# Third layer: ScalarE takes the absolute values from the source, and divides the input

**Trace summary.** One profiled execution on the slowest core, in us unless ns is written; L12 is line 12 of the kernel. 1 busy time (PEld: TensorE's weight loads), 2 busy tenths in 40 slices (PEclk: granted clock), 3 DMA queues, 4 the chain that ended last, 5 costly groups with the idle time before them and its releaser, 6 DMA issues.

```text
span 553.3 us, 7943 instructions
## 1 busy us (share of the span) xinstructions
PE 440.8 (80%) x1902; PEld 285.9 (52%) x1903; DVE 457.0 (83%) x788; ACT 233.3 (42%) x445; POOL 202.3 (37%) x228
## 2 busy tenths in 40 slices
PE   0778400699999999984386999996899999999984
PEld 0555300355665555652273767763456655656553
DVE  4999889399999999986766799778799979998963
ACT  5111511244454444433452445555358856623221
POOL 4532047577444444424717455567200010000000
PEclk9988755699999999997557899997999999999989
DMA  7995012222111111104797233320000000000000
GB/s 259 432 432 245 0 48 95 58 77 76 38 38 41 45 47 38 38 28 143 253 326 290 77 95 107 117 77 10 1 0 0 1 1 1 9 12 17 9 9 20
DMA packets 23012, 49.94 MB, mean 90 GB/s; under 512 B 3313, under 2 KB 16369, under 8 KB 22225
## 3 DMA queue, kind: packets, MB, share of 16 engines
q1 hardware_dynamic: 18048, 37.79, 18.5%
q0 software_dynamic: 3792, 10.88, 6.6%
q10 hardware_dynamic: 1152, 1.05, 0.6%
HBM read 37.39 MB, written 12.32 MB: 90 GB/s over the span
## 4 chain that ended last, share of the span: by engine, by line
PE 46%; DVE 27%; issue 12%; POOL 8%; DMA 2%; ACT 2%; DVEq 1%; SPq 0%; POOLq 0%; ACTq 0%
PE psA L610 14%; PE psB L610 12%; PE psY L610 12%; PE psH L558 5%; POOL slots L449 3%; DVE acc L1217 3%; DVE later L1203 2%; DVE spare L1243 2%; DVE both_b L1445 2%; DVE big L1418 2%; POOL ek L470 2%; PE psX L558 2%; POOL v_cb L470 2%; POOL slots L485 1%; DVE later L1234 1%
## 5 line engine op out<-in xcount | busy, mean ns | idle before, releaser
L610 PE MATMUL psA<-big,xgT 128*128 (+3 forms) x220 | 86.4, 505 | 1.7 <-ACT xgT L919 1.6
L610 PE MATMUL psB<-big,xgT 128*128 (+3 forms) x220 | 82.1, 484 | 0.0
L610 PE MATMUL psY<-big,hT_b 128*128 (+3 forms) x280 | 67.2, 380 | 2.0 <-ACT hT_b L934 1.2
L610 PEld LDWEIGHTS psB<-big,xgT 128*128 128x128 f32 (+1 forms) x220 | 36.9, 168 | 36.2 <-issue 26.2
L610 PEld LDWEIGHTS psY<-big,hT_b 128*128 128x128 f32 (+1 forms) x280 | 50.4, 191 | 8.3 <-issue 1.5
L919 ACT ACTIVATE xgT<-psX 128x256 f32<-128x256 f32 (+1 forms) x55 | 20.8, 378 | 75.5 <-PE psX L558 75.5
L610 PEld LDWEIGHTS psA<-big,xgT 128*128 128x128 f32 (+1 forms) x220 | 34.5, 172 | 25.3 <-issue 16.2
L427 POOL TENSOR_TENSOR acc<-acc,ratio 128x256 f32<-128x256 f32 x21 | 20.8, 989 | 62.9 <-DVE acc L1211 62.9
L1217 DVE RECIPROCAL acc<-acc 128x256 f32<-128x256 f32 x24 | 41.8, 1740 | 0.5 <-POOL acc L427 0.5
L541 POOL TENSOR_TENSOR v_cb<-ek,ratio (+1 forms) x16 | 12.6, 801 | 80.3 <-ACT ek L1157 77.4
L1211 DVE TENSOR_TENSOR_SCAN acc<-decay,later,spare 128x256 f32<-128x256 f32 x48 | 33.4, 738 | 4.4 <-ACT spare L903 1.9
(11 more groups left out here) (262 smaller groups left out, 1032.8 us busy)
## 6 DMA issues: line engine op xcount, KB each, us to landing
big<-w_in SPq DMA_DIRECT2D x3, 4096.0 KB, 32.2
big<-w_in SPq DMA_DIRECT2D x6, 704.0 KB, 9.9
xg<-slots SPq DMA_DIRECT2D x31, 128.0 KB, 2.0
slots<-r SPq DMA_DIRECT2D x3, 1024.0 KB, 10.1
spare<-w3q_in POOLq DMA_DIRECT2D x12, 256.0 KB, 3.0
ys<-y_b SPq DMA_DIRECT2D x23, 128.0 KB, 1.7
big<-w_in SPq DMA_DIRECT2D x3, 768.0 KB, 11.5
big<-w_in SPq DMA_DIRECT2D x6, 352.0 KB, 4.1
```

The source lines that it names most:

```text
L610: mm = pe.matmul(ps, a, b, start=(i == 0), stop=(i == len(terms) - 1))
```

**Timings so far.**

| | before |
|---|---|
| median of three runs | 557.2 us |
| profiled execution | 555.21 us, span 553.3 us |
| mean granted TensorE clock | 0.901 of full speed; 1.00 from 390 to 450 us, where the third layer runs |
| busy of the span: TensorE, VectorE, ScalarE, GpSimd | 440.8, 457.0, 233.3, 202.3 us |
| 416 to 424 us (8 us): TensorE, VectorE, ScalarE | 7.99, 7.08, 6.46 us |
| absolute values on ScalarE: input (256 columns), hidden row (704) | 0.41, 0.79 us |

**Computes.**

```python
def _reorder_quantize_x(x, idx):
    scale = jnp.max(jnp.abs(x)) / GLOBAL_DIV
    xr = (x / scale)[:, idx]
    scale_x = jnp.max(jnp.abs(xr), axis=1, keepdims=True) / FP8_MAX
    qx = _fp8(xr / scale_x)
    return (qx, scale_x, scale)
...
qx, sx, sc = _reorder_quantize_x(xf, up_reorder_index)
g = _qlinear(qx, sx, sc, w_gate, up_reorder_index, out_idx=down_reorder_index)
u = _qlinear(qx, sx, sc, w_up, up_reorder_index, out_idx=down_reorder_index)
t = jax.nn.silu(g) * u
qt, st, sct = _reorder_quantize_x(t, down_reorder_index)
y = _qlinear(qt, st, sct, w_down, down_reorder_index)
```

**Change tried.** In the third layer VectorE no longer hands the quotient to ScalarE, but the inverse scale times 2^20, one number a row. ScalarE takes the absolute values from the undivided source with that number as its scale. For the input, ScalarE makes the quotient too, in a pass of its own ahead of the absolute values. For the hidden row VectorE still divides, and waits for that division's end before it goes on. The last round of ScalarE's loop is taken out of the loop, since the inputs of the fourth layer stay as they were.

```diff
--- before.py
+++ after.py
@@ -1127,28 +1127,35 @@
             abs_unit(U2 + U3 + 2, wr, wr_m)
             keep_hT(S1, T1 - 1, hT_b, F1)
 
-            def abs_x(t):
+            def abs_x(t, scaled_row=None):
 
                 act.wait_ge(x_divided, t + 1)
-                act.activation(x_m, x_b, ACT.Abs, scale=ROUND).then_inc(x_abs, 1)
+                if scaled_row is not None:
+                    act.activation(x_b, row(c_tok, scaled_row), ACT.Copy, scale=xs[:, 2, 0:1])
+                    act.activation(x_m, row(c_tok, scaled_row), ACT.Abs, scale=xs[:, 0, 0:1]).then_inc(x_abs, 1)
+                else:
+                    act.activation(x_m, x_b, ACT.Abs, scale=ROUND).then_inc(x_abs, 1)
 
             def abs_h(t, F):
 
                 act.wait_ge(h_divided, t + 1)
-                act.activation(h_m[:, 0:F], q_b[:, 0:F], ACT.Abs, scale=ROUND).then_inc(h_abs, 1)
+                if F == F2:
+                    act.activation(h_m[:, 0:F], h_w[:, 0:F], ACT.Abs, scale=qs[:, 0, 0:1]).then_inc(h_abs, 1)
+                else:
+                    act.activation(h_m[:, 0:F], q_b[:, 0:F], ACT.Abs, scale=ROUND).then_inc(h_abs, 1)
 
 
             keep_last2(2)
-            abs_x(0)
+            abs_x(0, 0)
             keep_xT(S23, 0, first=True, dst=xT_h)
             for t in range(AHEAD, TILES):
                 sigmoid_x(t, gather_used, TILES + t + 1)
-            abs_x(1)
+            abs_x(1, 1)
             silu(S23, 0, silu_w, F2, first=True, scale=col(x_scale, 0))
             keep_xT(S23, 1, dst=xT_h)
             abs_h(0, F2)
             silu(S23, 1, silu_w, F2, scale=col(x_scale, 1))
-            abs_x(2)
+            abs_x(2, 2)
 
             def sigmoid3(t):
 
@@ -1156,7 +1163,7 @@
                 act.wait_ge(S23.y_sb, t + 1)
                 act.activation(row(sig, t), row(x_tok, t), ACT.Sigmoid).then_inc(sig_done, 1)
 
-            def step(t, F_before, F_now, F_then, sigmoid=None, first=False, last=False):
+            def step(t, F_before, F_now, F_then, sigmoid=None, first=False, last=False, scaled_x=False):
                 if sigmoid is not None:
                     sigmoid3(sigmoid)
                 keep_xT(S23, t + 1, dst=xT_h if F_then == F2 else xgT)
@@ -1164,12 +1171,13 @@
                 abs_h(t, F_now)
                 silu(S23, t + 1, silu_w, F_then, scale=col(x_scale, t + 1) if F_then == F2 else 1.0)
                 if not last:
-                    abs_x(t + 2)
-
-            step(1, F2, F2, F2, first=True)
-            step(2, F2, F2, F2)
-            with act.Fori(3, TILES - 1) as t:
-                step(t, F2, F2, F2, t - 3)
+                    abs_x(t + 2, t + 2 if scaled_x else None)
+
+            step(1, F2, F2, F2, first=True, scaled_x=True)
+            step(2, F2, F2, F2, scaled_x=True)
+            with act.Fori(3, TILES - 2) as t:
+                step(t, F2, F2, F2, t - 3, scaled_x=True)
+            step(TILES - 2, F2, F2, F2, TILES - 5)
             step(TILES - 1, F2, F2, F3, TILES - 4)
             step(TILES, F2, F3, F3, TILES - 3)
             step(TILES + 1, F3, F3, F3, TILES - 2)
@@ -1429,7 +1437,12 @@
                 link(z.largest())
                 link(z.scale())
                 link(z.inverse())
-                z.divided().then_inc(semaphore, 1)
+                if z.s is not None:
+                    ts(z.q[:, 0, 0:1], z.q[:, 2, 0:1], ROUND, None, ALU.mult).then_inc(semaphore, 1)
+                    if z.size == F2:
+                        link(z.divided())
+                else:
+                    z.divided().then_inc(semaphore, 1)
 
             def round_weights(z, n):
 
@@ -1746,7 +1759,7 @@
             steps.but_last()
             finish(down_b, U2 + U3 + 2)
             steps.all()
-            first_x.divided().then_inc(x_divided, 1)
+            ts(xs[:, 0, 0:1], xs[:, 2, 0:1], ROUND, None, ALU.mult).then_inc(x_divided, 1)
             add_y(S1, T1 - 1, TILES - 1)
             dve.wait_ge(x_abs, 1)
             link(first_x.add())
@@ -1757,7 +1770,7 @@
             only_x(1)
             h_and_x(0, H2, X2, 2)
             with dve.Fori(1, TILES - 2) as t:
-                steps.enter(t - 1, 8)
+                steps.enter(t - 1, 9)
                 h_and_x(t, H2, X2, t + 2, lambda: add_y2(t - 1))
             steps.leave(TILES - 3)
             for t in (TILES - 2, TILES - 1):
```

**After the run.** Change in run time: +0.35%.

The changed kernel takes 558.48 us (median of 18 runs) against 556.65 us before (18 runs); the ratio is 1.0035 with a 95% interval of 1.002 to 1.0049, so it is slower by 1.9 us (1.1 to 2.7 us).

The account below looks back on a forecast made before the run. The prediction took VectorE, working without a gap in the third layer's rounds with TensorE's side as long, as the bound. Five rounds at 0.3 us (1.5 us) plus 0.2 us for the first tile, some hidden, gave 558.6 us, range 557.2 to 560.2 us.

Parts of the forecast that it names:

- its own term: Third layer's rounds: VectorE's wait for the hidden row's division, net 0.3 us a round, 1.5 us over five loop rounds.
- the wait lengthens VectorE's round by 0.3 us: Third layer, hidden row: 0.07 us small operation, 0.08 us lost overlap, 0.25 us register work, less 0.1 us gained.
- What VectorE saves on the input: Third layer, each round: dropping the input's division gains VectorE 0.1 us, as a small multiplication still occupies its queue.
- five rounds of the loop give 1.5 us: Third layer's loop: 0.3 us more a round over five rounds makes 1.5 us; the two static rounds pay little.
- some of the sum would be hidden: Third layer: part of the added time disappears where VectorE had waited for TensorE; no size given.
- ScalarE's second pass over the input is paid for by its earlier start on the hidden row: Third layer: ScalarE's absolute values of the hidden row start about 0.5 us earlier, paying for its extra pass.
- the first tile costs 0.2 us, since ScalarE makes two passes there: Third layer's first tile: ScalarE now makes two passes of 0.4 us, costing 0.2 us.
- The other side: Third layer: link costs 0.15 us, shorter input saves 0.25 us, round shrinks 0.1 us, near 556.8 us; faster 0.10.

**Why the prediction was right in its time, and wrong in where the time lies.**

The forecast was 558.6 us, 1.4 us more than the 557.2 us that stood before; measured were 558.48 us, 1.9 us more than 556.65 us in the same set of runs (ratio 1.0035, 1.002 to 1.0049).

**The main cause.** About 0.4 us of the loss are VectorE's longer rounds in the third layer, where it waits for the hidden row's division. The other 1.5 us, by difference, are put down to TensorE's clock in the last two tiles: in the traces the stretch from the last product of silu and up to the last addition took 18.11 us after the change and 17.14 us before, with longer at half clock. With TensorE kept busy there by matmuls without use, in both kernels, the clock stayed at its full level, the last stretch took 15.45 us in both, and the difference between the kernels fell from 1.9 us to 0.35 us (554.77 against 554.42 us; by the means 0.2 us, from -0.6 to 1.0 us). Time at half clock in the whole kernel, from the mean granted clock of all runs, was 109.2 us against 106.6 us, but most of it lies ahead of the third layer, and over single runs of the kernel before it does not go with the time, so it is the weaker evidence. The prediction had no term for the clock. Its number came out right by luck: its own term was too large by about as much as the missing one.

**The prediction: the wait lengthens VectorE's round by 0.3 us.** The mechanism was right. From the hidden row's inverse to the maximum of the input, the traces show 0.71 us before and 1.09 us after, 0.38 us more; the prediction had 0.40 us (0.07 for the small multiplication, 0.08 for the lost overlap, 0.25 for the queue's register work behind the wait). In the first round, which stands outside the loop, the division and the maximum came 0.50 us apart before and 0.61 us after (393.13 to 393.63, 393.08 to 393.69), so two thirds of the wait's cost in the loop, 0.32 us, go with the loop's register work. With the wait put alone into the kernel before, rounds that nothing else held grew by 0.3 us and the kernel by 2.0 us. What VectorE saves on the input, which it no longer divides, was mis-sized: 0.19 us instead of 0.1 us. So a round gets 0.2 us longer, not 0.3 us.

The Trainium skill, "VectorE: DVE Perf Modes", section "The DRAIN you can't avoid", says of a chain of eight copies that a semaphore after each costs nothing extra, and that a next operation that is not held starts earlier. The trace agrees with the second half (before the change the maximum began 0.08 us before the division's end) and not with the first: 0.51 us from start to start became 0.83 us, 0.25 us of it idle, where the next operation takes its address from registers.

**The prediction: five rounds of the loop give 1.5 us.** This step failed. The five rounds took 37.23 us before and 37.55 us after, 0.32 us more. In the kernel before, two of those rounds had been held by other things: in the second the last subtraction took 0.92 instead of 0.42 us, while GpSimd was at work, and in the third VectorE had waited 0.34 us for TensorE; the changed kernel's even rounds of 7.55 us cover both. The prediction said that some of the sum would be hidden; its forecast lies 0.3 us under the sum of its terms, 1.7 us, and about 1.2 us were hidden or never lost.

**The prediction: ScalarE's second pass over the input is paid for by its earlier start on the hidden row.** Right for the whole change, by a narrow margin. With ScalarE dividing the input and the hidden row left as it was, VectorE waited 0.62 us for that pass in a round, and the kernel took 558.25 us, 2.2 us more than before; with the whole change but the division no longer waited for, it waited 0.22 us. ScalarE's absolute values of the hidden row, which start earlier, pay for the pass, and nothing is left over: taking VectorE's wait away shortened the rounds from the third on only from 7.54 to 7.52 us, so there the wait is one of two limits of nearly equal length.

**The prediction: the first tile costs 0.2 us, since ScalarE makes two passes there.** It is 0.1 us in the trace: from the last result added in the second layer's loop to the first product of silu and up it takes 25.63 us instead of 25.54 us.

**The other side.** The way to a faster kernel, which the prediction held less likely, was that the wait would cost 0.15 us, the queue's register work being done ahead of it. It cost 0.32 us, more than twice that.

**The clock.** In the trace before, TensorE is at half clock (1.2 GHz) while it multiplies down of the last tile but one; after, while it transposes the hidden row of the last tile and multiplies its first half. Ahead of either it had stood idle, waiting for VectorE and ScalarE: 0.74 and 1.11 us before, 2.90 us after. The length of the wait alone does not decide it: before, the same wait of 2.90 us came later without a fall, and after, waits of 0.73 and 1.11 us passed without one. The stretch took 17.14 us and 18.11 us. Delays went the same way, without settling it: 0.85 us of useless work before the fourth layer cost the kernel before 1.8 us with 3.2 us more low-clock time (the interval, 0.8 to 2.8 us, reaches down to the delay itself), and 2.14 us cost the changed kernel only 0.7 us with 3.4 us less.

The Trainium skill, "TensorE: Matmul & The Clock Gate", section "HAM oscillation — how this bites in real kernels", says that a TensorE which waits between short pieces of work has its clock taken back and begins the next piece slowly. The traces agree, though not every such wait had this effect: with the waits filled, the same stretch took 15.45 us, 1.7 and 2.7 us less.

**What stays open.** Why the clock falls at the costlier place in the changed kernel was not isolated, nor how often it does so, since each kernel was traced once. And the changed kernel without the wait took 0.9 us (0.2 to 1.5 us) more than the kernel before, though its rounds were 0.3 us shorter, the last stretch no longer (16.99 us) and its low-clock time the same; neither the wait nor the clock accounts for that.

**What to carry to other kernels.**

A wait inside one engine's own stream can cost more than the overlap that it ends: here, in a loop, the queue's register work for the next operation moved behind it, 0.25 us a round against an overlap of 0.08 us. Before work is moved to an engine with idle time, follow its chain to the point where someone waits for it: ScalarE was idle a fifth of each round and had no room for 0.4 us. And where a difference of half a microsecond in the middle shows as two at the end, look where TensorE's granted clock falls; a few useless matmuls in the idle times of the last tiles made the kernel before 1.6 us faster (0.9971) and the changed one about 3.2 us (0.9978 against 1.0035), about as much as the change moved or more.

**What was not expected of the hardware.**

- Two kernels that differ by 0.45 us in the rounds differ by 1.9 us in time, and a delay of 0.85 us made 1.8 us; in both traces the clock falls at another place of the last two tiles than before.
- The rounds of one kernel repeat within 0.02 us from one execution to the next, while its time spreads over 2.0 to 5.6 us.
- A matmul in fp32 leaves two rows in the trace: ten for five useless matmuls of 256 columns, 0.43 us a matmul, and sixteen for the eight of the fourth layer's down product, 3.72 us or 0.47 us a matmul.
